# When small weights, expert weights and edge keys of a two-layer metaformer kernel are loaded

## The chip, the cores and the metric

The kernel runs on one core of one Trainium2 chip. The metric is device time in microseconds, the median of three runs. An engine here is one of TensorE (PE, with its weight loads as PEld), VectorE (DVE), ScalarE (ACT), GpSimd (POOL) and SyncE (SP). SP computes nothing: it issues the DMAs between HBM and on-chip memory, in the order of its instructions, and it can wait for semaphores between them.

## The reference

`x` has 256 channels and 64 x 64 positions, which are 4096 tokens. Two layers follow each other, each a convolution block and a feed-forward block with residuals:

```python
# layer 0
x = x + L0_conv(_ln_c(x))      # qkv = w_qkv @ x; 8 heads of 32; q, k l2-normed;
                               # softmax((q k^T) * temperature) v; w_proj @ out
t = t + L0_ffn(_ln_t(t))       # logits = mean(x) @ Wr + br; top 2 of 8 experts for all tokens;
                               # sum of top_w * (gelu(x W1 + b1) W2 + b2); layer norm with gamma, beta
# layer 1
x = x + L1_conv(_ln_c(x))      # h = W1 x + b1; correlation of h with its 5 x 5 neighbours, softmax,
                               # weighted sum; gate = sigmoid(relu(W2 h + b2)); Wout (gate * sum) + bout
t = t + L1_ffn(_ln_t(t))
```

```python
def L1_ffn(x, W_gat, att_src, att_dst, b_gat, ln_gamma, ln_beta, W1, b1, W2, b2, edge_index):
    h = (x @ W_gat).reshape(M, HEADS, NUM_EXPERTS)             # 4 heads, 4 experts
    a_src, a_dst = (h * att_src).sum(-1), (h * att_dst).sum(-1)
    e = leaky_relu(a_src[src] + a_dst[dst], 0.2)               # 1,048,576 edges and self loops
    e_max = segment_max(e, dst)
    ee = exp(e - e_max[dst]); alpha = ee / (segment_sum(ee, dst)[dst] + 1e-16)
    agg = segment_sum(h[src] * alpha, dst) + b_gat
    scores = layernorm(agg, ln_gamma, ln_beta).reshape(M, HEADS, NUM_EXPERTS).mean(1)
    w = softmax(top 2 of scores)
    return sum over ei of g[ei] * (gelu(x @ W1[ei] + b1[ei]) @ W2[ei] + b2[ei])
```

## The kernel before

The program is a straight sequence of stages. Each is a function that opens a block with one instruction stream for each engine; the streams of a block meet only through semaphores, and all engines pass a barrier at its end. So nothing of a stage starts before the last instruction of the stage ahead has ended, DMAs included where SP waits for them. The order within an engine is the order of the code; there is no planner.

In the order of the program, with the time at which each begins in the trace:

- constants and iotas, 0 us;
- `qkv_stage`, about 11 us: x comes in eight chunks of 512 tokens through two buffers. For each chunk PE takes the mean over channels, DVE centres, POOL squares, PE takes the variance, and PE multiplies by wqkv; SP stores k in a scratch tensor and loads it back stacked;
- `attention_stage`, 237 us, the longest;
- `projection_stage`, 1365 us: PE multiplies by wproj into PSUM, DVE adds x, which SP loads again into `residual`;
- `layer_norm_stage` as ln_ffn, 1410 us; `routing_stage`, 1454 us: logits from the token mean, a softmax, the two experts; `expert_stage`, 1462 us, which also sorts out the edges into a scratch tensor of keys; ln_out, 1784 us; ln_conv, 1838 us;
- `conv_in_stage`, 1888 us: h = cw1 x + cb1, the gate, and a padded copy of h in a buffer that POOL clears first;
- `conv_out_stage`, 1921 us: grams of h against its neighbours, a mask that POOL makes with eight selects, softmax, the output product;
- a clearing of semaphores, then ln_graph, 2023 us;
- `node_features_stage`, 2069 us: PE multiplies by w_gat (L1710), ACT copies, PE transposes (L1721). Beside it `ClampedCount` (L1617 to L1670) counts edges: SP loads keys (L1623), DVE makes one-hot rows, and PE multiplies them after its features; DVE then copies the features (L1745), takes the two products with `att`, and SP stores them as `node_scratch` (L1701), which the end of the stage waits for;
- `edge_max_stage`, 2126 us: the edges that are sure to be there (`SureEdges`: keys, a decoding in ten DVE instructions L2048 to L2062, and gathered rows) come first. POOL gathers rows of `node_scratch` by decoded keys (L1812), eight gathers for the first turn, and then reduces the least feature over partitions (L1810); DVE and PE start from there. The dense expert products of layer 1 fill PE's gaps from here on;
- `node_max`, `edge_sum`, `gates` and `gated_sum`, from 2358 us to the end.

A stage loads its own weights at its head. `DenseExperts.load` (L2483 to L2486) is four DMAs, 2 MB each for ew1 and ew2, then eb1 and rows of eb2; in the program before it is called by SP in `node_features_stage`, between the load of w_gat and those of att_src and att_dst, and PE there waits for all three loads (`loaded` at 49). A semaphore made by `Memory.sem` begins at 1, by an increment of SP before the stage, unless told to begin at 0.

## Time and profile before

| | |
|---|---|
| median of three runs | 2805.02 us (2790.83 to 2811.74) |
| the profiled execution | 2803.14 us |
| its span | 2800.3 us |
| PE busy | 2513.5 us, 90% |
| DVE busy | 1849.2 us, 66% |
| ACT busy | 1389.8 us, 50% |
| POOL busy | 261.3 us, 9% |
| bytes moved by DMA | 62.40 MB |
| mean granted clock of PE | 0.95 |

The share of PE is an average over stages that differ much: attention keeps PE busy nearly throughout, while the short stages in the middle have idle time at their heads. In a row of the timeline the figures in front are start and length in microseconds; then engine, line, operation, the tile written and the tiles read, the number of instructions that the row merges, and in brackets how long the engine sat idle before it and what released it. An engine with a q (SPq) is its sequencer, which issues the DMAs; the length is then that of the issue, not of the transfer.

### The profile page before, as it was taken

To read this page: it belongs to the slowest core of one execution; us is meant where nothing else is said; L and a number is where in the kernel's file an instruction comes from. 1 tells how busy PE (TensorE), PEld (TensorE's weight loads), DVE (VectorE), ACT (ScalarE), POOL (GpSimd) and SP (SyncE) were. 2 spreads that over 40 slices of the span, in tenths; PEclk is the share of its full clock that TensorE was granted. 3 is DMA by queue.
4 is the path that set the end of the run, shared out by engine and by line. 5 is a ranking of instruction groups with operands and counts; after the bars stand their busy time and mean duration, and the time that the engine had idled before them with its cause. 6 is when DMAs were issued, how large, how long until landed. Compare 5 with 4: busy or idle time off the path is not lost. (4 is left out here: it accounts for less than half of the span.)

```text
span 2800.3 us, 38771 instructions
## 1 busy us (share of the span) xinstructions
PE 2513.5 (90%) x14444; PEld 1225.0 (44%) x14444; DVE 1849.2 (66%) x3073; ACT 1389.8 (50%) x1575; POOL 261.3 (9%) x248
## 2 busy tenths in 40 slices
PE   6995999999999999999867999787764997999998
PEld 4771222222222222222243555464543775666666
DVE  2554888888888888888448999354643664434663
ACT  1335999999999999999301111004300221223211
POOL 2220000000000000000020000131023212522000
PEclk9998999999999999999888999888986999999999
DMA  1212000000110000000102110000021000000000
GB/s 57 68 45 98 9 9 8 9 9 8 39 39 8 9 8 9 9 8 1 64 19 87 45 45 15 1 3 3 1 70 9 3 2 5 4 2 3 8 23 30
DMA packets 55105, 62.40 MB, mean 22 GB/s; under 512 B 19234, under 2 KB 45090, under 8 KB 54434
## 3 DMA queue, kind: packets, MB, share of 16 engines
q1 hardware_dynamic: 50594, 59.23, 6.7%
q0 software_dynamic: 4352, 1.06, 0.9%
q8 instruction: 98, 1.61, 0.2%
q14 instruction: 61, 0.50, 0.1%
HBM read 42.99 MB, written 17.27 MB: 22 GB/s over the span
## 5 line engine op out<-in xcount | busy, mean ns | idle before, releaser
L607 ACT ACTIVATE program_residual<-attention_s_ps,attention_neg_bound 128x1024 f32<-128x1024 f32 x684 | 712.9, 1117 | 37.1 <-PE attention_s_ps L525 20.6
L525 PE MATMUL attention_s_ps<-attention_q_stack,k_stacks 128*128 128x512 f16 x2048 | 519.9, 382 | 34.2 <-DMA attention_q_stack<-qk_scratch 24.3
L525 PEld LDWEIGHTS attention_s_ps<-attention_q_stack,k_stacks 128*128 128x128 f16 x2048 | 158.3, 98 | 515.6 <-ACT program_residual L607 242.7
L607 ACT ACTIVATE attention_probs<-attention_s_ps,attention_neg_bound 128x1024 f32<-128x1024 f32 x340 | 357.1, 1117 | 18.0 <-PE attention_s_ps L525 9.7
L537 PE MATMUL attention_o_ps<-program_residual,v_all 128*32 128x512 f32 x2736 | 329.0, 598 | 0.0
L631 DVE TENSOR_TENSOR attention_quad_sums<-attention_half_sums 128x1024 f32<-128x1024 f32 x256 | 313.6, 1225 | 8.8
L624 DVE TENSOR_TENSOR attention_half_sums<-program_residual 128x1024 f32<-128x1024 f32 x172 | 204.4, 1220 | 50.6 <-ACT program_residual L607 50.6
L624 DVE TENSOR_TENSOR attention_half_sums<-attention_probs,program_residual 128x1024 f32<-128x1024 f32 x172 | 204.4, 1219 | 42.9 <-ACT program_residual L607 42.9
L624 DVE TENSOR_TENSOR attention_half_sums<-program_residual,attention_probs 128x1024 f32<-128x1024 f32 x168 | 199.6, 1219 | 42.2 <-ACT attention_probs L607 42.2
L537 PE MATMUL attention_o_ps<-attention_probs,v_all 128*32 128x512 f32 x1360 | 163.5, 598 | 0.0
L2545 PE MATMUL dense_hidden_ps<-graph_normed,experts_w_sb 128*128 128x512 f32 x320 | 153.5, 605 | 9.4 <-ACT dense_hidden L2571 8.1
L2555 PE MATMUL dense_y_ps<-experts_w_sb,dense_hidden 128*128 128x256 f32 x640 | 152.8, 383 | 4.7 <-ACT dense_hidden L2571 2.8
L2571 ACT ACTIVATE dense_hidden<-dense_hidden_ps,experts_b_sb 128x512 f32<-128x512 f32 x80 | 54.8, 687 | 205.7 <-PE dense_hidden_ps L2545 205.7
L537 PEld LDWEIGHTS attention_o_ps<-program_residual,v_all 128*32 128x32 f32 x2736 | 71.6, 109 | 174.9 <-issue 170.1
L1161 PE MATMUL expert_hidden_ps<-normed,expert_w_sb 128*128 x256 | 124.8, 616 | 16.0 <-DVE expert_b_sum L1249 12.7
L548 PE MATMUL attention_den_ps<-attention_quad_sums,attention_ones 128*32 128x512 f32 x1024 | 136.4, 605 | 2.0 <-DVE attention_quad_sums L631 2.0
L1181 ACT ACTIVATE expert_hidden<-expert_hidden_ps,expert_b_sb 128x512 f32<-128x512 f32 x64 | 43.1, 686 | 188.3 <-PE expert_hidden_ps L1161 188.2
L2555 PEld LDWEIGHTS dense_y_ps<-experts_w_sb,dense_hidden 128*128 128x128 f32 x640 | 120.4, 192 | 32.9 <-issue 13.0
L808 POOL TENSOR_TENSOR ln_ffn_x_squared<-ln_ffn_x_centred 128x1024 f32<-128x1024 f32 x8 | 15.1, 1892 | 1205.1 <-DVE ln_ffn_x_centred L826 1205.1
L1154 PE MATMUL expert_y_ps<-expert_hidden,expert_w_sb 128*128 128x512 f32 x256 | 117.7, 593 | 0.0
L2661 ACT ACTIVATE dense_hidden<-dense_hidden_ps,experts_b_sb 128x512 f32<-128x512 f32 x48 | 33.0, 687 | 157.4 <-PE dense_hidden_ps L2613 157.4
L2623 PE MATMUL dense_y_ps<-experts_w_sb,dense_hidden 128*128 128x256 f32 x384 | 93.4, 388 | 10.6 <-DVE moe_weighted_fresh L2674 10.2
(447 smaller groups left out, 3250.3 us busy)
## 6 DMA issues: line engine op xcount, KB each, us to landing
k_stacks<-qk_scratch SPq DMA_DIRECT2D x64, 128.0 KB, 2.9
attention_q_stack<-qk_scratch SPq DMA_DIRECT2D x64, 128.0 KB, 2.9
expert_raw<-in_edges SPq DMA_DIRECT2D x16, 512.0 KB, 5.0
qkv_x_in<-in_x SPq DMA_DIRECT2D x8, 512.0 KB, 4.4
qk_scratch<-qkv_k_parts SPq DMA_DIRECT2D x32, 128.0 KB, 2.0
program_residual<-in_x SPq DMA_DIRECT2D x1, 4096.0 KB, 13.5
keys_scratch<-expert_key_chunk SPq DMA_DIRECT2D x8, 512.0 KB, 3.0
experts_w_sb<-in_ew SPq DMA_DIRECT2D x2, 2048.0 KB, 11.5
```

The source lines that it names most:

```text
L525: mm = nc.tensor.matmul(s_ps[:, n % AHEAD, i], kst[:, j, t * P:(t + 1) * P], qst[:, G % 2, j], start=True, stop=True)
L537: mm = nc.tensor.matmul(o_ps[32 * j:32 * j + 32], v_sb[:, G // NCH * J + j, t], slot(U * B + J * odd + j)[:, i], start=t == 0, stop=t == N ...
L548: mm = nc.tensor.matmul(d_ps[32 * j:32 * j + 32], ones[:], quad[:, B % 2, j], start=w == 0, stop=w == BLOCKS - 1, skip_group_check=True)
L607: nc.scalar.activation(slot(n), s_ps[:, n % AHEAD], ACT.Exp, bias=nbias[:, h:h + 1], scale=1.0 / (QS * KS)).then_inc(exp_done, 1)
L624: dve.tensor_tensor(half[:, j], slot(U * B + j), slot(U * B + J + j), ALU.add).then_inc(half_done, 1)
L631: dve.tensor_tensor(quad[:, B % 2, two], half[:, two, 0], half[:, two, 1], ALU.add)\
L1154: mm = nc.tensor.matmul(y_ps[:, b, o], w2[:, q // KF, q % KF, o * P:(o + 1) * P], hid[:, q % 4], start=q == 0, stop=q == 2 * KF - 1)
L1161: mm = nc.tensor.matmul(h_ps[:, q % 2], w1[:, q // KF, k, (q % KF) * P:(q % KF + 1) * P], xn[:, k, bass.ds(n * CH, CH)], start=k == 0, sto ...
L2545: mm = nc.tensor.matmul(x.h_ps[:, u % 2], x.w1[:, e, c, f * P:(f + 1) * P], x.xn[:, c, n * CH:(n + 1) * CH], start=c == 0, stop=c == KC - 1)
L2555: mm = nc.tensor.matmul(x.y_ps[:, j], x.hid[:, u % 4, j * P:(j + 1) * P], x.w2[:, e, f], start=f == 0 and j % 2 == 0, stop=f == 3, skip_gr ...
L2571: nc.scalar.activation(x.hid[:, u % 4], x.h_ps[:, u % 2], ACT.Gelu, bias=x.b1[:, e, f:f + 1])\
L2623: mm = nc.tensor.matmul(x.y_ps[:, j], x.hid[:, u % 4, j * P:(j + 1) * P], x.w2[:, e, f], start=f == 0 and j % 2 == 0, stop=f == 3, skip_gr ...
```

## The change

It has four parts.

1. A class `SmallWeights` holds 14 small weights (wproj, wr, br, gamma, beta, cw1, cw2, cb1, cb2, cwoT, cbo, wgat, att_src, att_dst) for the whole program. SP loads them in the first stage, after it has issued the third chunk of x. In the later stages SP waits for `small.loaded` and increments a semaphore `opened`; the engines that waited for the stage's loads wait for `opened`. In ln_out DVE waits for `small.loaded` itself, and in node_features SP increments `opened` without a wait.
2. In the first stage SP issues the first chunk of x ahead of wqkv and temp, and PE waits for wqkv only after the first mean and variance.
3. `DenseExperts.load` is called by SP in ln_graph instead of in node_features.
4. The keys of the sure edges are loaded by SP and decoded by DVE in node_features instead of in edge_max; the decoding stands after the clamped count and ahead of the copy of the features.

The core of the diff; the stages left out (routing, conv_in, conv_out) change as projection does.

```diff
+class SmallWeights:
+
+    def __init__(self, m):
+        self.wproj = m.sb("wproj_sb", [P, KC, C])
+        self.wr = m.sb("wr_sb", [P, KC, 8])
...
+        self.loaded = m.sem("weights_loaded")
+
+    ALL = 16 * 14 + 1
+
+    def load(self, sp, a):
+        sp.dma_start(self.wproj[:], a["wprojT"].rearrange("(k p) o -> p k o", p=P)).then_inc(self.loaded, 16)
...
@@ qkv_stage
         @block.sync
         def _(sp):
-            sp.dma_start(w[:], w_v).then_inc(w_loaded, 16)
-            sp.dma_start(tb[:], temp.rearrange("(a h) -> a h", a=1).to_broadcast([P, HEADS])).then_inc(t_loaded, 16)
-
...
-            for n in range(2):
-                load_x(n)
+            load_x(0)
+            sp.dma_start(w[:], w_v).then_inc(w_loaded, 16)
+            sp.dma_start(tb[:], temp.rearrange("(a h) -> a h", a=1).to_broadcast([P, HEADS])).then_inc(t_loaded, 16)
+            load_x(1)
             for n in range(NCH):
                 if n + 2 < NCH:
                     sp.wait_ge(centred, n + 2)
                     load_x(n + 2)
+                if n == 0:
+                    small.load(sp, a)
                 if n >= 1:
                     store_k(n - 1)
             store_k(NCH - 1)
...
-            pe.wait_ge(w_loaded, 17)
             mean(0, 0, 0)
             variance(0)
+            pe.wait_ge(w_loaded, 17)
             chunk(0, 0, 0, True, first=True)
@@ projection_stage
-            sp.dma_start(w[:], wprojT.rearrange("(k p) o -> p k o", p=P)).then_inc(w_loaded, 16)
+            sp.wait_ge(small.loaded, SmallWeights.ALL)
+            sp.sem_inc(opened, 1)
             sp.dma_start(res[:], x.rearrange("(k p) n -> p k n", p=P)).then_inc(x_loaded, 16)
...
-            pe.wait_ge(w_loaded, 17)
+            pe.wait_ge(opened, 1)
@@ layer_norm_stage
         if affine is not None:
+            gb = affine.gb
+
+        if loads is not None:
             @block.sync
             def _(sp):
-                for q in range(2):
-                    sp.dma_start(gb[:, q], affine[q]).then_inc(loaded, 16)
+                loads(sp)
...
-                        dve.wait_ge(loaded, 32)
+                        dve.wait_ge(affine.loaded, SmallWeights.ALL)
@@ node_features_stage
-            sp.dma_start(wg[:], a["wgat"].rearrange("(k p) o -> p k o", p=P)).then_inc(loaded, 16)
-            experts.load(sp, a)
-            sp.dma_start(att[:, 0], a["att_src"].rearrange("(a n) -> a n", a=1).to_broadcast([P, 16])).then_inc(loaded, 16)
-            sp.dma_start(att[:, 1], a["att_dst"].rearrange("(a n) -> a n", a=1).to_broadcast([P, 16])).then_inc(loaded, 16)
+            sp.sem_inc(opened, 1)
+            edges_sure.load(sp, keys_dram, plan)
             clamped_count.sync(sp)
             sp.wait_ge(feat_ready, 2)
...
-            pe.wait_ge(loaded, 49)
+            pe.wait_ge(opened, 1)
             h_of(0)
...
             clamped_count.vector(dve)
-            dve.wait_ge(loaded, 49)
+            edges_sure.decode(dve)
             dve.wait_ge(t_ready, NCH + 1)
@@ edge_max_stage
-            edges_sure.decode(dve)
             chain(dve.memset(table[:], 0.0), step, 0)
@@ load_keys
-    if sure is not None:
-        sp.dma_start(sure.keys[:], keys_dram[:, bass.ds(start, 2 * SURE * TURN)]).then_inc(sure.loaded, 16)
@@ SureEdges
+    def load(self, sp, keys_dram, plan):
+        start = sp.value_load(plan[0:1, 2:3], min_val=0, max_val=EC)
+        sp.dma_start(self.keys[:], keys_dram[:, bass.ds(start, self.COLS)]).then_inc(self.loaded, 16)
@@ the program
-            layer_norm_stage(nc, "ln_graph", res, xn, 1e-5, ones_mean, ident)
+            experts = DenseExperts(nc, Memory(nc, gs, "experts"))
+            layer_norm_stage(nc, "ln_graph", res, xn, 1e-5, ones_mean, ident, loads=lambda sp: experts.load(sp, a))
```

The order of the DMAs on SP's queue in the first stage before: wqkv, temp, then chunks of x and stores of k (`qk_scratch`). A row gives the line, the operation, the tile written and the tile read, with the shape.

```order
L136 DMA qkv_wqkv_sb<-in_wqkvT 128x2x768
L137 DMA qkv_temp_all<-in_temp 128x8
L140 DMA qkv_x_in<-in_x 128x2x512 x4
L159 DMA qk_scratch<-qkv_k_parts 128x512 x4
L140 DMA qkv_x_in<-in_x 128x2x512
```

And in the changed kernel, the same queue (the lines of the 14 small loads are L46 to L59; nine of the 14 stand here):

```order
L174 DMA qkv_x_in<-in_x 128x2x512
L198 DMA qkv_wqkv_sb<-in_wqkvT 128x2x768
L199 DMA qkv_temp_all<-in_temp 128x8
L174 DMA qkv_x_in<-in_x 128x2x512 x2
L46 DMA program_wproj_sb<-in_wprojT 128x2x256
L47 DMA program_wr_sb<-in_wr 128x2x8
L48 DMA program_br_sb<-in_br 1x8
...
L57 DMA program_w_gat<-in_wgat 128x2x16
L59 DMA program_att<-in_att_src 128x16
L59 DMA program_att<-in_att_dst 128x16
L174 DMA qkv_x_in<-in_x 128x2x512
L193 DMA qk_scratch<-qkv_k_parts 128x512 x4
```

The first chunk has moved ahead of wqkv and temp, and the small loads stand between the third and the fourth chunk.

SP's queue in node_features before: the loads of the stage with the dense experts among them, then the loads of the count keys in a loop over turns (`program_plan` holds the number of turns), and the store of the features.

```order
L1695 DMA nodes_w_gat<-in_wgat 128x2x16
L2483 DMA experts_w_sb<-in_ew 128x8x512
L2484 DMA experts_w_sb<-in_ew 128x16x256
L2485 DMA experts_b_sb<-in_eb 128x16
L2486 DMA experts_b_rows<-in_eb 128x1024
L1697 DMA nodes_att<-in_att_src 128x16
L1698 DMA nodes_att<-in_att_dst 128x16
L1617 TENSOR_LOAD program_plan
...
L1623 DMA count_keys<-keys_scratch 128x64
...
L1701 DMA node_scratch<-graph_feat 128x32x20
```

In the changed kernel, where L774 ends the block of ln_graph and L1730 opens that of node_features:

```order
L2519 DMA experts_w_sb<-in_ew 128x8x512
L2520 DMA experts_w_sb<-in_ew 128x16x256
L2521 DMA experts_b_sb<-in_eb 128x16
L2522 DMA experts_b_rows<-in_eb 128x1024
L774 UNCONDITIONAL_BRANCH
L1730 UNCONDITIONAL_BRANCH
L2075 TENSOR_LOAD program_plan
...
L2076 DMA edges_keys<-keys_scratch 128x32
L1654 TENSOR_LOAD program_plan
...
L1660 DMA count_keys<-keys_scratch 128x64
```

The expert loads stand in the stage ahead, and a register load and the edge keys stand ahead of the count keys.

DVE at the end of node_features and the head of edge_max before (L1676 ends the one block, L1917 opens the other):

```order
L1670 COPY program_clamped<-count_clamped_ps 128x32
L1745 COPY graph_feat<-nodes_hT_ps 128x32x16
...
L1750 COPY nodes_products<-nodes_products 128x16
L1676 UNCONDITIONAL_BRANCH
L1917 UNCONDITIONAL_BRANCH
...
L2048 TENSOR_SCALAR edges_key_int<-edges_keys 128x32
...
L2062 TENSOR_SCALAR edges_hi<-edges_hi 128x32
L1975 MEMSET graph_table 128x128
```

And in the changed kernel:

```order
L1707 COPY program_clamped<-count_clamped_ps 128x32
L2084 TENSOR_SCALAR edges_key_int<-edges_keys 128x32
...
L2098 TENSOR_SCALAR edges_hi<-edges_hi 128x32
L1780 COPY graph_feat<-nodes_hT_ps 128x32x16
...
L1785 COPY nodes_products<-nodes_products 128x16
...
L2009 MEMSET graph_table 128x128
```

The ten instructions of the decoding stand between the clamped count and the copy of the features.

## Rows read from the trace of the kernel before

**Rows 1.** Windows: stretch, length, busy PE PEld DVE ACT POOL, PEclk, DMA, GB/s

```profile
237.00:1364.00 1127.00, 1112.88 (x7360) 308.60 (x7360) 944.50 (x849) 1060.39 (x1025) 0.00 (x0) 1.00 0.04 12
...
2022.00:2068.50 46.50, 41.92 (x224) 30.93 (x224) 21.03 (x25) 3.40 (x9) 15.14 (x8) 0.85 0.00 1
```

**Rows 2.** Timeline, start of the first stage.

```profile
12.68 0.44 SPq L136 DMA_DIRECT2D qkv_wqkv_sb<-in_wqkvT  x1
...
13.68 24.90 SPq L140 DMA_DIRECT2D qkv_x_in<-in_x  x4
18.51 0.17 DVE L430 TENSOR_SCALAR qkv_qk_scale<-qkv_temp_all 128x8 f32<-128x8 f32 x1 [7.56 <-DMA qkv_temp_all<-in_temp]
...
19.87 3.75 PE L190 MATMUL qkv_mean_ps<-qkv_x_in,program_ones_mean 128*128 128x512 f32 x4 [19.87 <-DMA qkv_x_in<-in_x]
```

**Rows 3.** One line's instructions, the loads of x chunks (L140).

```profile
DMA to landing us min/median/max: 3.6/4.4/6.9
```

**Rows 4.** Timeline, projection.

```profile
1365.02 0.40 SPq L698 DMA_DIRECT2D projection_wproj_sb<-in_wprojT  x1
...
1379.27 2.35 DVE L723 TENSOR_TENSOR program_residual<-program_residual,projection_proj_ps 128x1024 f32 x2 [14.78 <-DMA program_residual<-in_x]
```

**Rows 5.** Timeline, routing.

```profile
1453.97 0.09 DVE L919 TENSOR_SCALAR routing_token_mean<-program_col_sum 128x2 f32<-128x2 f32 x1
...
1455.95 0.25 PE L894 MATMUL routing_logits_ps<-routing_wr_sb,routing_token_mean 128*1 128x8 f32 x4 [3.98 <-DMA routing_br_sb<-in_br]
```

**Rows 6.** Timeline, start of conv_in.

```profile
1887.85 3.95 POOL L1379 MEMSET h_padded<- 128x4624 f32 x1 [8.57 <-POOLq L734]
1888.44 0.38 SPq L1340 DMA_DIRECT2D conv_in_cw_sb<-in_cw1T  x1
...
1891.95 5.79 PE L1358 MATMUL conv_in_h_ps<-conv_normed,conv_in_cw_sb 128*128 128x512 f32 x8 [5.64 <-DMA conv_in_cb_sb<-in_cb]
```

**Rows 7.** Timeline, start of conv_out.

```profile
1921.87 5.43 POOL L1470 TENSOR_SCALAR_AFFINE_SELECT conv_out_mask<-conv_out_mask 64x408 f32<-64x408 f32 x8 [0.16 <-POOL conv_out_mask L1463]
...
1924.35 3.09 PE L1480 MATMUL conv_out_gram_ps<-h_padded,h 128*128 128x408 f32 x4 [5.93 <-DMA conv_out_bout_sb<-in_cbo]
1927.65 1.01 DVE L1545 SCALAR_TENSOR_TENSOR conv_out_scores<-conv_out_gram_ps,conv_out_mask 128x816 f32<-128x816 f32 x1 [8.88 <-PE conv_out_gram_ps L1480]
```

**Rows 8.** Timeline, node_features.

```profile
2069.84 0.38 SPq L1695 DMA_DIRECT2D nodes_w_gat<-in_wgat  x1
...
2087.33 5.29 PE L1710 MATMUL nodes_h_ps<-graph_normed,nodes_w_gat 128*16 128x512 f32 x8 [20.14 <-DMA nodes_att<-in_att_dst]
2087.48 0.20 DVE L1657 TENSOR_SCALAR count_key_int<-count_keys 128x64 int32<-128x64 f32 x1 [16.79 <-DMA count_keys<-keys_scratch]
...
2106.30 0.42 PE L1721 MATMUL nodes_hT_ps<-program_ident,nodes_h_chunk 16*128 16x16 f32 x4 [0.33 <-ACT nodes_h_chunk L1731]
...
2111.74 0.25 DVE L1666 TENSOR_SCALAR program_counts<-program_counts,count_packed_flag 128x64 f32<-128x64 f32 x1 [12.02 <-PE count_hist_counts_ps L1052]
```

**Rows 9.** Timeline, start of edge_max.

```profile
2126.35 0.29 POOL L1803 TENSOR_SCALAR_AFFINE_SELECT emax_lower<-emax_lower 128x128 f32<-128x128 f32 x1
...
2130.31 0.18 DVE L2048 TENSOR_SCALAR edges_key_int<-edges_keys 128x32 int32<-128x32 f32 x1 [13.69 <-DMA edges_keys<-keys_scratch]
...
2131.67 0.18 DVE L2062 TENSOR_SCALAR edges_hi<-edges_hi 128x32 f32<-128x32 f32 x1
...
2132.78 1.29 POOL L1812 DMA_INDIRECT edges_src_rows<-node_scratch,edges_src  x1 [6.14 <-DVE edges_hi L2062]
...
2148.79 0.39 POOL L1810 PARTITION_ALL_REDUCE emax_neg_all<-emax_neg_feat  x1 [5.97 <-issue]
```

**Rows 10.** DMA issues: tile, engine, count, KB each, median us to landing.

```profile
count_keys<-keys_scratch SPq DMA_DIRECT2D x2, 32.0 KB, 5.2
...
nodes_att<-in_att_dst SPq DMA_DIRECT2D x1, 8.0 KB, 6.6
```

**Rows 11.** The page's part on DMA queues: kind, packets, MB, share.

```profile
q8 instruction: 98, 1.61, 0.2%
```

More of the change, by code:

```diff
@@ L78, in _, with qkv_stage @@
                                pattern=[[-1, P]], channel_multiplier=1).then_inc(filled, 1)
-def qkv_stage(nc, x, wqkvT, temp, qk_dram, v_sb, kst, landed, ones_mean, block_ones, ident):
-    x_v = x.rearrange("(k p) n -> p k n", p=P)
-    w_v = wqkvT.rearrange("(k p) o -> p k o", p=P)
+def qkv_stage(nc, a, small, qk_dram, v_sb, kst, landed, ones_mean, block_ones, ident):
+    temp = a["temp"]
+    x_v = a["x"].rearrange("(k p) n -> p k n", p=P)
+    w_v = a["wqkvT"].rearrange("(k p) o -> p k o", p=P)
     TILES = CH // P
@@ L683, in _, with projection_stage @@
             divide(GROUPS - 1)
-def projection_stage(nc, x, wprojT, attn, res):
+def projection_stage(nc, x, small, attn, res):
     with ExitStack() as s:
         m = Memory(nc, s, "projection")
-        w = m.sb("wproj_sb", [P, KC, C])
+        w = small.wproj
         o_ps = m.ps("proj_ps", [P, 2, KC, CH])
-        w_loaded, x_loaded = m.sem("w_loaded"), m.sem("x_loaded")
+        x_loaded = m.sem("x_loaded")
         projected, added = m.sem("projected"), m.sem("added")
+        opened = m.sem("opened", 0)
         block = s.enter_context(nc.Block())
@@ L1371, in step @@
                 mm.then_inc(t_ready, 1)
-            pe.wait_ge(loaded, 65)
+            pe.wait_ge(opened, 1)
             h_of(0, 0)
@@ L1447, in conv_out_stage, with _ @@
         aT_ready, att_ready, o_ready, added = (m.sem(x) for x in ("aT_ready", "att_ready", "o_ready", "added"))
+        opened = m.sem("opened", 0)
         block = s.enter_context(nc.Block())
+        @block.sync
+        def _(sp):
+            sp.wait_ge(small.loaded, SmallWeights.ALL)
+            sp.sem_inc(opened, 1)
         def pipeline(step):
@@ L1453, in pipeline @@
                 step(H // 2, H % 2)
-        @block.sync
-        def _(sp):
-            sp.dma_start(wo[:], a["cwoT"]).then_inc(loaded, 16)
-            sp.dma_start(bo[:], a["cbo"]).then_inc(loaded, 16)
         @block.gpsimd
@@ L1511, in step @@
                     out(n - 1)
-            pe.wait_ge(loaded, 33)
+            pe.wait_ge(opened, 1)
             gram(0)
@@ L1583, in _ @@
             dve.wait_ge(masked, 10)
-            dve.wait_ge(loaded, 33)
+            dve.wait_ge(opened, 1)
             score(0, 0)
@@ L1670, in vector, with node_features_stage @@
         dve.tensor_copy(self.clamped[:], self.o_ps[:]).then_inc(self.copied, 1)
[L1673 removed]
+def node_features_stage(nc, small, edges_sure, xn, feat, adst, node_dram, keys_dram, plan, counts, clamped, ident):
     with ExitStack() as s:
         m = Memory(nc, s, "nodes")
[L1678 to L1679 removed]
+        wg, att = small.wg, small.att
         hc = m.sb("h_chunk", [16, 2, CH])
@@ L1712, in h_of @@
                 mm.then_inc(h_ready, 1)
-            pe.wait_ge(loaded, 49)
+            pe.wait_ge(opened, 1)
             h_of(0)
@@ L2783, in program @@
             gates = g.sb("gates", [P, NT, NE])
-            experts = DenseExperts(nc, Memory(nc, gs, "experts"))
-            node_features_stage(nc, a, experts, xn, feat, adst, node_dram, keys_dram, plan, counts, clamped, ident)
+            edges_sure = SureEdges(Memory(nc, gs, "edges"))
+            node_features_stage(nc, small, edges_sure, xn, feat, adst, node_dram, keys_dram, plan, counts, clamped, ident)
             later = Memory(nc, gs, "dense")
```

96 lines of the change are left out of this document (55 added, 41 removed).

## The prediction

> **What bounds the kernel now.** The profiled execution took 2803.14 us, of which 2800.3 us are its span; the median of the runs shown is 2805.02 us, 1.9 us more. The sum below is made against 2803.14.
>
> I read the windows by stage first. The stages run one after another with a barrier between, so a wait at the head of a stage is paid in full, and one inside it only where it is the last to end. The longest stage, attention, is TensorE's: 1112.88 of 1127.00 us busy at granted clock 1.00, with DMA share 0.04 [rows 1]. No edit falls inside it. So what counts is the heads of the short stages, and there I read the timeline for the first matmul and what released it. Five times it is a DMA that SyncE issued only when the stage opened: x in the first stage [rows 2], br in routing [rows 5], a bias in conv_in [rows 6] and conv_out [rows 7], and, far the longest, att_dst in node_features: 20.14 us of idle time [rows 8]. One POOL wait is of the same kind: the first gather of edge_max waits 6.14 us for decoded keys [rows 9].
>
> **The change, part by part.**
>
> *First chunk in front.* SyncE's first issue is at 12.68 us and x's at 13.68, behind wqkv and temp; x landed for the matmul at 19.87 [rows 2], 6.2 us after its issue. Now x is issued at 12.68 with nothing ahead. Chunks of this line took 3.6 to 6.9 us, median 4.4 [rows 3]: the mean starts between 16.3 and 17.1 instead of 19.87, and I take the middle, -3.2 us. If VectorE waits for temp, which stood at 18.51 when it was second in the queue [rows 2] and is third now, the centring can lose up to about 0.8 of that. Ends: -2.4 and -3.5. wqkv is wanted only after mean, centring, squares and variance, some 10 us later, so its later landing is covered; without that cover it would cost the microsecond by which it is later. The 14 small loads are issued between chunks 2 and 3, each at some 0.4 us like the issues of rows 4 and 6, some 6 us in all; chunk 3 isn't issued until the second chunk is centred, over 10 us on. Cost nothing.
>
> *Projection.* This is not where the stall seems to be. PE waits for wproj, but the stage is set by the residual's x: VectorE starts at 1379.27 on that DMA [rows 4]. It was issued behind wproj's issue (0.40 us plus a gap), and wproj is a sixteenth of its 4 MB, which took nearly 14 us: up to 0.86 us of queue. So -1.0, between -0.4 and -1.2; PE's earlier start only lengthens its next wait.
>
> *Routing.* The token mean is there at 1454.06 (1453.97 + 0.09), the logits start at 1455.95 on br [rows 5]. With 0.2 us to wake PE the gain is -1.5; between -1.2 and -1.7.
>
> *ln_out.* Gamma and beta were wanted 20 us after their issue there: 0.
>
> *conv_in.* PE starts at 1891.95 on the last of four loads, the first of which was issued at 1888.44 [rows 6]. Now one increment takes the place of the four: PE starts about 1888.6, so -3.3 (-2.9 to -3.5). Late next would be POOL's clearing of h_padded, which ends at 1891.80 [rows 6]; the copy into it comes behind half of PE's eight matmuls (2.9 of 5.79 us) and VectorE's bias, so not before 1892.
>
> *conv_out.* PE idles 5.93 us for cbo [rows 7], which invites -2 us or more. But the first score waits for POOL's mask as well, eight selects ending at 1927.30, and starts at 1927.65 [rows 7]. So -0.2, at best -0.35, at worst 0.
>
> *Expert weights into the norm ln_graph.* That stage is 46.50 us long with DMA share 0.00 [rows 1], and the whole queue took from 2069.84 to 2087.33 in node_features [rows 8]. The load fits nearly three times; no engine there waits for a DMA, and SyncE has nothing else to issue. Cost 0, gain counted below; if the cover were gone, up to 17.4 us would come back.
>
> *node_features.* Without the queue PE starts at once when the stage opens, about 2069.9 in place of 2087.33: -17.4 us. What is late next? PE's feature phase runs 19.4 us, 2087.33 to 2106.72, and the histogram follows. VectorE's one-hots for it began at 2087.48, also held by a load behind the queue, and were done 12.02 us before 2111.74, at 2099.72 [rows 8]: 12.24 us of work. The keys would be issued at about 2072.1 (my estimate: behind two register loads of some 1 us and one issue), and they landed 5.2 us after their issue [rows 10]; that puts the one-hots' end near 2089.5, PE's phase ends near 2089.3: level, so 0 to 0.5 us lost. One step is added on VectorE's path: the decoding of the edge keys, ten instructions from 2130.31 to 2131.85, 1.54 us [rows 9], now before the feature copy. The load of these keys is one more SyncE issue and register load ahead of the count keys, already in the 2072.1. Sum -17.4 + 1.54 = -15.9. The first eight matmuls took 5.29 us; in conv_in eight took 5.79 [rows 6], and at the full clock they cannot take less than half. Ends -15.0 and -18.5.
>
> *edge_max.* The first gather at 2132.78 waited for the last decoding step, which ended 2131.85; POOL was free from 2126.64 (2126.35 + 0.29) [rows 9]. Now it starts at 2126.95 to 2127.6: -5.4, between -5.0 and -5.9. Behind it come seven gathers, a gap of 5.97 us, and the reduction at 2148.79 that releases VectorE and PE [rows 9]; the gap belongs to POOL and moves along. The keys of the next turn are wanted only behind that reduction.
>
> Sum: -3.2 - 1.0 - 1.5 - 3.3 - 0.2 - 15.9 - 5.4 = -30.5, so 2803.14 - 30.5 = 2772.6; I say **2773**. The ends add to -26.9 and -34.6: 2768.5 to 2776.2.
>
> **The rivals.**
>
> *A load that disturbs the norm.* Instruction blocks come by DMA too: 98 packets of 16.4 KB [rows 11], one in about 29 us of span, so one or two in ln_graph. A load of a few KB behind the experts landed 6.6 us after its issue [rows 10], where in conv_in all four were issued and landed in 3.5 us [rows 6]. If each block is held up by 3.1 to 6.6 us and an engine stands for it, 3 to 13 us come back: 2776 to 2786. For it: every engine of the norm is in one tight chain. Against it: blocks have their own queue. The Trainium skill, DMA: Bandwidth & Descriptors, section Queues, rings and completion order, has each DMA engine take turns between queue rows packet by packet; by that rule a block waits for a packet, not for the queue, the price is near 0, and this rival falls. The row of the late att_dst can't decide, since that load sat in the same queue as the experts.
>
> *The keys become the wait of node_features.* If count keys land late, or POOL and SyncE open slower than read, VectorE's one-hots set the stage and 6 to 10 us of the 15.9 stay: 2779 to 2783. The two ends at 2089.3 and 2089.5 speak for it, the idle queue against it.
>
> *The first stage gives nothing.* The small loads are mostly pieces of a few bytes for each partition; if they hold up chunk 3 or the k stores, the 3.2 us go and 1 to 3 more: 2776 to 2779.
>
> *Slower, by the clock.* Attention has 1112.88 us of PE work at granted clock 1.00 [rows 1]. If the throttle took it down there, each 0.01 of mean clock costs about 11 us; from 0.97 on it outweighs the gain of 30.5, and at 0.95, 56 us, the kernel is about 1% slower: 2829. Nothing in the change touches that stage but its start.
>
> *It doesn't do what it says.* The waits on the small loads are on loads that ended 1300 us earlier; an extra hop over SyncE at each head could eat the small gains, 9.2 us, not the 21 of the last two steps: 2782.
>
> **How the numbers follow.** Forecast 0.60, the disturbed norm 0.13, the keys 0.12, the first stage 0.08, the extra hop 0.04, slower 0.03. A difference of 1%, 28 us, is about what a measurement of this kernel can tell from no change; against 2805.02 the line is at 2777.0. The forecast lies only 4 us under it, and the runs shown spread over 21 us. Of the forecast's 0.60 I put 0.50 under the line, of the others 0.06: faster 0.56, same 0.41, slower 0.03. The forecast's ends with some 6 us for the median's own scatter give 2762; at the top the range takes in the first two rivals and ends at 2786.
>
> **What would show it.** PE's first matmul of node_features within 3 us of the norm's last, in place of 20.14 idle; the norm still 46.5 us long; the first gather right behind POOL's select; conv_in's idle 5.64 down to about 2.3, while conv_out's first score keeps its distance from the stage's start; the first mean at 16.3 to 17.1; projection's add about 1 us earlier in its stage. It would be wrong if the norm grew, if VectorE's one-hots ended well after PE's feature phase, or if attention's granted clock moved.

## The result and the profile after

The changed kernel took 2754.36 us (median of four runs, 2749.42 to 2759.16), the kernel before 2797.93 us in the same session (four runs, 2789.80 to 2811.74). The ratio is 0.9846 [0.9814, 0.9878]: 1.5% faster, more than the 1% at which the prediction drew its line, and 7.6 us under the predicted range. The profiled execution took 2759.16 us.

The page of the changed kernel, span and busy times:

```profile
span 2757.3 us, 38775 instructions
PE 2503.9 (91%) x14444; PEld 1215.9 (44%) x14444; DVE 1849.6 (67%) x3073; ACT 1388.6 (50%) x1575; POOL 260.6 (9%) x248
```

PE is 9.6 us less busy, though the change removes no matmul. That is the first sign of something beside the edits: the same matmuls took less time, and the mean granted clock of this execution is 0.955, where the profiled execution of the kernel before had 0.950. The idle time that the prediction counted on went too. Here are the heads of the stages it spoke of, on the timeline of the changed kernel:

```profile
12.43 0.44 SPq L174 DMA_DIRECT2D qkv_x_in<-in_x  x1
...
16.25 3.46 PE L228 MATMUL qkv_mean_ps<-qkv_x_in,program_ones_mean 128*128 128x512 f32 x4 [16.25 <-DMA qkv_x_in<-in_x]
20.05 0.17 DVE L468 TENSOR_SCALAR qkv_qk_scale<-qkv_temp_all 128x8 f32<-128x8 f32 x1 [9.36 <-DMA qkv_temp_all<-in_temp]
...
20.28 1.29 DVE L409 TENSOR_TENSOR qkv_x_centred<-qkv_x_in,qkv_mean_ps 128x512 f32<-128x512 f32 x2
...
1360.17 0.40 SPq L739 DMA_DIRECT2D program_residual<-in_x  x1
...
1373.82 2.35 DVE L763 TENSOR_TENSOR program_residual<-program_residual,projection_proj_ps 128x1024 f32 x2 [14.19 <-DMA program_residual<-in_x]
...
1448.62 0.25 PE L935 MATMUL routing_logits_ps<-program_wr_sb,routing_token_mean 128*1 128x8 f32 x4 [2.29 <-SPq L928]
...
1871.79 5.40 PE L1395 MATMUL conv_in_h_ps<-conv_normed,program_cw_sb 128*128 128x512 f32 x8 [2.12 <-SPq L1380]
...
1901.58 3.09 PE L1517 MATMUL conv_out_gram_ps<-h_padded,h 128*128 128x408 f32 x4 [3.72 <-SPq L1490]
1906.78 1.01 DVE L1582 SCALAR_TENSOR_TENSOR conv_out_scores<-conv_out_gram_ps,conv_out_mask 128x816 f32<-128x816 f32 x1 [8.56 <-POOL conv_out_mask L1507]
```

Against [rows 2] the first mean starts at 16.25 instead of 19.87. VectorE's wait for temp ends at 20.05, just ahead of the centring at 20.28. The mean had ended at 19.71, and before the centring began 0.12 us behind the mean, so the third place in the queue cost some 0.45 us in this execution. In routing and conv_in the releaser in brackets is no longer a DMA but SyncE's increment, and conv_in's idle time is 2.12 instead of 5.64 [rows 6]. In conv_out PE also starts earlier in its stage, but the first score now names POOL's mask as its releaser: what was said to be late next is.

node_features and edge_max, same view:

```profile
2051.54 5.30 PE L1745 MATMUL nodes_h_ps<-graph_normed,program_w_gat 128*16 128x512 f32 x6 [2.63 <-SPq L1732]
2055.27 0.20 DVE L1694 TENSOR_SCALAR count_key_int<-count_keys 128x64 int32<-128x64 f32 x1 [2.86 <-DMA count_keys<-keys_scratch]
...
2071.53 0.42 PE L1756 MATMUL nodes_hT_ps<-program_ident,nodes_h_chunk 16*128 16x16 f32 x4 [0.33 <-ACT nodes_h_chunk L1766]
...
2077.00 0.25 DVE L1703 TENSOR_SCALAR program_counts<-program_counts,count_packed_flag 128x64 f32<-128x64 f32 x1 [9.50 <-PE count_hist_counts_ps L1093]
2078.09 0.17 DVE L2084 TENSOR_SCALAR edges_key_int<-edges_keys 128x32 int32<-128x32 f32 x1
...
2083.48 0.38 SPq L1736 DMA_DIRECT2D node_scratch<-graph_feat  x1
...
2093.21 1.29 POOL L1847 DMA_INDIRECT edges_src_rows<-node_scratch,edges_src  x1 [0.57 <-POOL emax_lower L1838]
...
2109.19 0.39 POOL L1845 PARTITION_ALL_REDUCE emax_neg_all<-emax_neg_feat  x1 [5.94 <-issue]
2110.34 2.08 PE L1874 MATMUL emax_dst_rows_ps<-program_ident,emax_columns 128*128 128x128 f32 x8 [32.41 <-DVE emax_columns L1964]
```

PE waits 2.63 us where it waited 20.14 [rows 8]. VectorE's histogram rows began at 2055.27 and were done 9.50 us before 2077.00, at 2067.5, while PE's transposes ran to 2071.95: the keys are not the wait. The first gather comes 0.57 us after POOL's own select, where it waited 6.14 for the decoding [rows 9]. The 5.94 us ahead of the reduction moved along, as said.

That keys and PE's phase would be level, as the prediction had it, did not come: the one-hots have 4.4 us to spare. The prediction took 5.2 us from issue to landing of the count keys [rows 10], but that was the time behind the expert queue. The keys' landing in the changed kernel, and the issue of a small load behind the experts in the kernel before:

```profile
DMA to landing us min/median/max: 1.7/1.7/1.7
```

```profile
2071.40 7.96 SPq L2485 DMA_DIRECT2D experts_b_sb<-in_eb  x1
```

In the kernel before SyncE stood 7.96 us in that one issue, so what came behind it was issued late as well as landed late.

So each mechanism is seen. But the profiled pair differs by 43.98 us where 30.5 were forecast. Stage lengths, worked out from the first instruction of each stage (the first stage from its first DMA issue to attention's first matmul), tell where the rest is (us; A and B are the first pair, the others repeats and experiments, told below):

```
            before  before  after  after  after  small_ experts_ x_     experts_
             (A)    again    (B)   again  third   only    only   first   behind
first stage 225.11  221.99 221.37 217.99 219.03  221.79  222.06  222.42  216.99
projection   47.09   45.29  46.01  45.77  45.68   46.00   46.18   45.84   45.67
routing       8.74    8.87   7.04   7.04   7.05    7.05    8.89    8.81    7.05
ln_out       54.93   52.99  51.19  51.02  51.04   51.53   58.26   51.24   55.44
ln_conv      49.22   49.41  43.07  42.94  42.54   43.05   48.86   43.08   49.14
conv_in      33.42   33.45  29.50  27.81  30.63   29.50   32.74   33.45   29.51
ln_graph     44.79   44.79  47.41  44.79  46.05   47.43   51.27   44.80   47.43
node_feat.   57.33   56.16  41.61  40.38  41.25   45.95   42.82   56.54   41.35
edge_max    232.89  232.67 227.82 227.53 227.99  232.16  232.68  232.86  227.90
span        2800.3  2794.6 2757.3 2747.4 2760.9  2770.5  2789.1  2790.8  2769.2
```

From A to B the seven stages that the change touches give 31.6 us. The other 11.4 us are in stages whose computing instructions and their order are the same (only ln_out loses two loads and ln_graph gains four): ln_conv alone is 6.15 us shorter. The windows of that stage in the kernel before (whole, then ten microseconds of it) and in the changed kernel; the third figure from the right is the granted clock:

```profile
1838.63:1887.85 49.22, 45.52 (x224) 34.83 (x224) 21.02 (x25) 2.11 (x8) 15.10 (x8) 0.80 0.00 1
1847.63:1857.63 10.00, 10.00 (x32) 7.18 (x31) 2.80 (x4) 0.27 (x2) 1.89 (x1) 0.54 0.00 0
```

```profile
1828.14:1871.21 43.07, 39.36 (x224) 29.85 (x224) 21.02 (x25) 2.10 (x8) 15.10 (x8) 0.92 0.00 1
1837.14:1847.14 10.00, 10.00 (x59) 7.37 (x59) 5.28 (x7) 0.79 (x3) 3.78 (x2) 1.00 0.00 0
```

Both have 224 matmuls, and VectorE's 21.02 us are equal to the hundredth. What differs is PE: in the same ten microseconds it is busy all the time in both, but at 0.54, close to the lower level of 1.2 GHz, it gets through 32 matmuls, and at 1.00 through 59.

### The profile page after: what moved, and what is told of

The parts are those of the page before. It is cut to its first block and busy times, and to the rows that moved or that the text cites. A ratio compares the mean times of both kernels' runs of the same rounds, so it can differ in the third digit from the quotient of the medians.

```text
span 2757.3 us, 38775 instructions
## 1 busy us (share of the span) xinstructions
PE 2503.9 (91%) x14444; PEld 1215.9 (44%) x14444; DVE 1849.6 (67%) x3073; ACT 1388.6 (50%) x1575; POOL 260.6 (9%) x248
## 5 line engine op out<-in xcount | busy, mean ns | idle before, releaser
L2581 PE MATMUL dense_hidden_ps<-graph_normed,experts_w_sb 128*128 128x512 f32 x320 | 152.5, 602 | 10.1 <-ACT dense_hidden L2607 8.8
```

Source lines behind the costliest of these rows:

```text
L2581: mm = nc.tensor.matmul(x.h_ps[:, u % 2], x.w1[:, e, c, f * P:(f + 1) * P], x.xn[:, c, n * CH:(n + 1) * CH], start=c == 0, stop=c == KC - 1)
```

## The experiments

Theories for the extra 11 us: **(edit)** the change moves the phase of PE's work and so lifts the clock of the norms for good; **(scatter)** the norms' clock differs from one execution to the next, and the pair compared happened to fall on two sides. Rival to the whole: the parts do not give what the sum says.

### The same two kernels again

No edit.

> The kernel before, unchanged, profiled a second time. Theory of the clock: the 12 us that the change gained over the sum of its terms come from stretches in which TensorE's granted clock happened to be at its lower level in the first profile (norms ln_out and ln_conv, the last stage), and the same program meets them elsewhere the next time; so at least one of ln_out (54.9 us then), ln_conv (49.2) and ln_graph (44.8) differs by over 2 us in this profile, while stages set by DMA or VectorE repeat within 0.3 us (node_features 57.3). Theory of the edit: these stages are as long again, within 1 us, and only an edit shortens them. Ratio to itself 1.00 within 0.005.

> The changed kernel, profiled a second time. Theory of the clock: node_features 41.6 us, conv_in 29.5 and the first stage again within 0.5 us, but ln_out (51.2), ln_conv (43.1) or ln_graph (47.4) move by over 2 us in at least one; the ratio over more rounds comes nearer to 0.989 (the sum of the terms, 31 us) than the 0.9846 measured first. Theory of the edit: 51.2, 43.1 and 47.4 again, ratio 0.9846 again.

Measured: before against before 1.0004 [0.9977, 1.0031] (2796.38 us), after 0.9864 [0.9825, 0.9904] (2756.85 us, six runs from 2749.16 to 2774.06). One and the same kernel spreads over 25 us in one session. The profile of before came with ln_out 1.94 us and the first stage 3.12 us shorter than A, the profile of after with ln_graph 2.62 us shorter than B. So stages scatter without any edit, and more of them than expected: node_features of before moved by 1.17 us, where 0.3 were expected, and of the changed kernel's stages that were to repeat within 0.5 us, node_features moved by 1.23, conv_in by 1.69 and the first stage by 3.38. ln_conv stood at 49 and 43 again, which kept the edit theory alive for that one norm.

That the scatter goes with TensorE's clock is seen in the whole times too. Over 74 runs of the kernel before in the sessions of the experiments, time and mean granted clock run against each other (correlation -0.91): the shortest took 2781.82 us at 0.954, the longest 2815.13 at 0.943.

### Small weights alone, experts alone

small_only is the change without its parts 2 to 4; one of the places, against the changed kernel:

```diff
@@ node_features_stage
             sp.sem_inc(opened, 1)
-            edges_sure.load(sp, keys_dram, plan)
+            experts.load(sp, a)
             clamped_count.sync(sp)
```

experts_only is the kernel before with the expert load in the norm (two of the places):

```diff
             sp.dma_start(wg[:], ...).then_inc(loaded, 16)
-            experts.load(sp, a)
@@ main
-            layer_norm_stage(nc, "ln_graph", res, xn, 1e-5, ones_mean, ident)
+            layer_norm_stage(nc, "ln_graph", res, xn, 1e-5, ones_mean, ident, loads=lambda sp: experts.load(sp, a))
```

> Only the 14 small weights are loaded in the first stage; x order, expert load and edge keys as before. Expected by stage against the profile before: first stage 0, projection -1.0, routing -1.5, conv_in -3.5, conv_out -0.3; node_features: PE starts at once, but the count keys still wait behind the experts, so VectorE's one-hots set it and it goes from 57.3 to about 48.7, -8.6. Sum -15: about 0.9947. Theory of the clock: ln_out and ln_conv fall anywhere between 43 and 55 us. Theory of the edit (the small weights' new place shortens these norms): ln_out 51 and ln_conv 43, 10 us more, about 0.991.

> Only the load of the dense experts is moved into ln_graph. node_features: PE waits for w_gat and att, alone in the queue now, about 3 us after their issue, so -14.5 (57.3 to about 43). If the load disturbs the norm, ln_graph is 2.6 us longer than the 44.8 before, as in the changed kernel (47.4), whatever the clock; by the theory of the clock its length goes by the stretches at the lower granted clock in it, not by the load. Sum -12 to -15: about 0.995.

Measured: small_only 0.9945 [0.9916, 0.9974] (2779.79 us), experts_only 0.9930 [0.9904, 0.9957] (2777.84 us). They shorten node_features by 10.5 and 13.7 us against the median of 56.5 us without either edit, most of the same 15: both take att_dst out from behind the experts. What each leaves is seen on its timeline. small_only:

```profile
2068.63 0.20 DVE L1694 TENSOR_SCALAR count_key_int<-count_keys 128x64 int32<-128x64 f32 x1 [15.67 <-DMA count_keys<-keys_scratch]
```

experts_only:

```profile
2078.64 5.24 PE L1714 MATMUL nodes_h_ps<-graph_normed,nodes_w_gat 128*16 128x512 f32 x8 [6.56 <-DMA nodes_att<-in_att_dst]
```

With the experts still ahead of the count keys VectorE waits 15.67 us for those: this is the keys rival, come true for this kernel and not for the change. With only the experts moved PE waits for its own loads, 6.56 us. For node_features in small_only 48.7 us were expected; it took 45.95.

ln_graph bears on the disturbed norm. The windows of that stage in the changed kernel, which loads 4 MB there, and in small_only, which loads nothing:

```profile
2003.05:2050.46 47.41, 44.95 (x224) 32.82 (x224) 21.03 (x25) 3.39 (x9) 15.14 (x8) 0.79 0.31 100
```

```profile
2003.58:2051.01 47.43, 44.96 (x224) 32.84 (x224) 21.02 (x25) 3.39 (x9) 15.14 (x8) 0.79 0.00 1
```

DMA share 0.31 against 0.00, and the lengths are 0.02 us apart at the same clock. And after_again, with the load, has 44.79, the value of both profiles of before, without it. experts_only, with the load, has the longest, 51.27 us; whole, then ten microseconds of it:

```profile
2022.36:2073.63 51.27, 48.23 (x224) 36.09 (x224) 21.03 (x25) 3.39 (x9) 15.14 (x8) 0.75 0.27 93
2030.00:2040.00 10.00, 10.00 (x40) 7.93 (x40) 1.58 (x3) 1.81 (x3) 3.63 (x2) 0.54 0.71 257
```

PE is busy there too, at the lower clock, and its waits in this norm name POOL, not a DMA. The traces also hold the rival's own case, an instruction block fetched beside the load. In the changed kernel the experts' packets run from 2004.09 to 2019.32, and a block of 16.4 KB starts at 2017.94, 14.94 us into the norm, and takes 0.98 us; in the kernel before, without a load, a block starts 14.62 us into the norm and takes 0.93. In the six profiles with a block inside the load it takes 0.97 to 1.39 us, in five without a load 0.93 to 1.15. So at equal clock the load costs the norm nothing, and a block is held up by some tenths at most; in that form the rival fell. The rule cited from the Trainium skill, DMA: Bandwidth & Descriptors, section Queues, rings and completion order, has a block wait for a packet and not for the queue; the trace agrees, with 0.98 against 0.93 us for the block. Whether the load makes the lower clock in this norm likelier is not settled: seven profiles with it lie between 44.8 and 51.3 us (median 47.4), five without it and without filler between 44.8 and 47.4 (median 44.8).

### One edit far from the norms, and one that moves the load

x_first is the kernel before with part 2 alone; experts_behind is the change with the load behind the keys in node_features:

```diff
+            load_x(0)
             sp.dma_start(w[:], w_v).then_inc(w_loaded, 16)
             sp.dma_start(tb[:], ...).then_inc(t_loaded, 16)
-            for n in range(2):
-                load_x(n)
+            load_x(1)
```

```diff
@@ node_features_stage
             clamped_count.sync(sp)
+            experts.load(sp, a)
             sp.wait_ge(feat_ready, 2)
```

> The kernel before with only the first chunk of x issued ahead of wqkv and temp. Predicted term: first stage 3.2 us shorter than the same clock gives without it, so 218.0 to 218.8 against 222.0 (or 221.5 to 222 against 225.1, where the first profile had it). Rival: the gain is lost before the stage ends, 222.0 again. All later stages as before; ratio 0.9988.

> The changed kernel with the load of the dense experts taken out of the norm and issued in node_features behind the count keys. By the mechanism predicted (the att loads and keys were stuck behind that queue, and the weights aren't used before edge_max) node_features is 40.4 to 41.6 us as in the changed kernel, and the total the same within what the clock moves, ratio 0.986. Rival, that the load disturbs whatever stage it lies in: node_features 1 to 3 us longer, since the feature store then waits behind 4.5 MB or the one-hots slow down, and ln_graph 44.8 for sure.

Measured: x_first 1.0003 [0.9980, 1.0026] (2793.45 us), experts_behind 0.9897 [0.9860, 0.9933] (2766.61 us, runs from 2749 to 2777). Windows of ln_conv in x_first:

```profile
1837.42:1880.50 43.08, 39.41 (x224) 29.90 (x224) 21.03 (x25) 2.10 (x8) 15.10 (x9) 0.92 0.00 1
```

and in experts_behind:

```profile
1834.08:1883.22 49.14, 45.42 (x224) 34.66 (x224) 21.02 (x25) 2.11 (x8) 15.10 (x8) 0.80 0.00 1
```

The short norm comes without the moved weights and the long one with them. So the weights are not what sets ln_conv, and the edit theory fell in that form. A weaker form stands: of the twelve profiles without filler, ln_conv took about 49 us in all three kernels that leave the first stage as it was (before twice, experts_only), and in one of the nine that edit it; the other eight took about 43. The scatter also reaches ln_ffn, which the table leaves out: 43.0 us in A, 47.4 in x_first and 49.7 in experts_behind, at granted clocks of 0.92, 0.82 and 0.79.

Two things more. experts_behind keeps node_features at 41.35: once the small weights and the keys are ahead of the load, where it stands does not matter there. And x_first gained nothing in its own stage, where 218.0 to 218.8 us were expected, though the mean starts at 16.59; the rival that the expectation names came. Its window from 33 to 60 us:

```profile
33.00:60.00 27.00, 27.00 (x120) 19.69 (x119) 13.29 (x29) 8.03 (x17) 6.01 (x5) 0.81 0.07 20
```

PE is busy all of it at a granted clock of 0.81, where that stretch had 0.94 in A and B and 0.99 and 1.00 in their repeats, and the stage came out at 222.42 us. The loss by the clock is read from this one profile.

### Matmuls in the gaps of the norms

If low clock follows idle PE, extra matmuls into scratch PSUM in the gaps should level the norms. Both kernels got the same addition: 42 behind the expert stage's histogram, 5 in each norm behind the second mean, 16 behind its pipeline.

```diff
+        fill_ps = m.ps("fill_ps", [P, P])
...
+            def fill(count):
+                for _ in range(count):
+                    nc.tensor.matmul(fill_ps[:], ones_mean[:], ident[:], start=True, stop=True)
...
-            pipeline(mean, variance, spread_out)
+            pipeline(first, variance, spread_out)
+            fill(16)
```

> The kernel before, with matmuls on constants, written to a spare PSUM bank that nobody reads, put into PE's gaps: 42 after the last expert matmul, 5 behind the second mean of each norm, 16 behind the last matmul of each norm. They feed nothing. Theory of the clock: what made ln_out (53 to 55 us) and ln_conv (49) longer in the kernel before than in the changed one (51, 43) is TensorE's lower clock after gaps, so here both come down to the changed kernel's lengths or below (at most 51 and 43.5), with the granted clock at 1.00 through the middle of each norm: about 8 to 12 us less than before, ratio 0.996. Theory of the edit: ln_conv stays at 49, since nothing of the weights is moved.

> The changed kernel with the same extra matmuls. Theory of the clock: norms as long as in warm_before within 0.5 us, so that the two warm kernels differ by the terms of the sum alone, 31 us; ln_graph at most 44.8; 2745 to 2750 us, ratio 0.984, with a narrower spread of runs. Theory of the edit: the norms stay 51, 43, 45 to 47, and the warm kernels differ by 36 us or more.

Measured: warm_before 1.0004 [0.9987, 1.0021] (2793.33 us), warm_after 0.9889 [0.9863, 0.9915] (2761.40 us, runs 4.4 us apart). The norms of the two were to agree within 0.5 us and did not: ln_out was 51.69 and 54.86, ln_conv 45.27 and 43.58. The whole time did not fall either, but saving and cost are mixed in it: ln_ffn, at 0.92 with and without filler, grew from 43.0 to 45.3 us by the filler itself. So what sends the clock down there is not settled by it. The runs did scatter less: standard deviations of 4.5 and 1.7 us, against 8.2 and 8.7 without filler. The difference of this pair, whose matmuls are equal, is 31.9 us by the medians and 32.8 by the means (standard error 1.5), some 2 to 3 us above the sum of the terms.

### Third repeat, the keys undone, and two further steps

no_keys undoes part 4. features_first lets VectorE copy the features before it closes the count; reduce_early also moves the reduction of the least feature from edge_max to node_features, with VectorE's two instructions ahead of it and the one behind it, which are not shown:

```diff
             clamped_count.vector(dve)
-            edges_sure.decode(dve)
             dve.wait_ge(t_ready, NCH + 1)
...
             dve.tensor_copy(prod[:, 0:1], prod[:, 1:2]).then_inc(feat_ready, 1)
+            clamped_count.vector_close(dve)
+            edges_sure.decode(dve)
```

```diff
@@ node_features_stage, on top of features_first
             clamped_count.gpsimd(pool)
+            pool.wait_ge(shift_in, 2)
+            pool.partition_all_reduce(fall[:], fneg[:], P, RMAX).then_inc(shift_out, 1)
@@ edge_max_stage
             for n in range(2 * SURE):
-                if n == 1:
-                    pool.wait_ge(shift_in, 2)
-                    pool.partition_all_reduce(fall[:], fneg[:], P, RMAX).then_inc(shift_out, 1)
```

> The changed kernel once more, beside the kernels of this group. Theory of the clock: over more runs the ratio to before comes to between 0.985 and 0.989 (the stages that an edit touches gave 31.5 us, the rest is the clock), and at least one norm differs by over 2 us from one of the two profiles so far (ln_out 51, ln_conv 43, ln_graph 47 and 45). Theory of the edit, already weak: 51 and 43 a third time.

> The changed kernel with load and decoding of the sure edge keys put back into edge_max. Predicted terms, undone: edge_max 5.4 us longer (227.6 back to about 232.8, the first gather waiting for the decoding again), node_features 1.5 us shorter (40.4 to 41.6 down to 38.9 to 40.1). Net 3.9 us slower than the changed kernel. Rival: the decoding was hidden in node_features and nothing is given back there: 5 us slower.

> The changed kernel with VectorE's order in node_features turned: it copies the features and takes the products as soon as PE's transposes are there, and only then closes the count and decodes the edge keys, which the store of the features (8 us) hides. In the changed kernel's trace the store is issued 33.0 us after the stage opens, 11.5 us after PE's last transpose; the copy and its products take 3.8 us. Expected: store issued about 26 us in, node_features 7 us shorter (about 34), 2750 us or less. Rival: the decoding and the count end later than the store, or PE's histogram is held up, and less than 3 us are gained.

> features_first, with the reduction of the least feature over partitions moved from between POOL's gathers in edge_max into node_features, where POOL is idle. In the changed kernel's trace POOL stands 5.94 us before that reduction. If the gap belongs to the reduction (POOL getting ready for it), it is hidden behind the feature store and edge_max is about 4 us shorter (227.6 to 223.6), since PE then waits only for the gathered rows. Rival: the gap belongs to the gathers ahead of it and stands there still, edge_max 227 again. Total 2746 or less by the first, 2750 by the second.

Measured against the kernel before (2795.96 us): after_third 0.9896 [0.9866, 0.9925] (2768.91 us), no_keys 0.9882 [0.9849, 0.9915] (2761.21), features_first 0.9872 [0.9847, 0.9897] (2760.57), reduce_early 0.9816 [0.9785, 0.9847] (2747.23). The whole times of the first three can't be told apart: no_keys was to be 3.9 us slower than the changed kernel, features_first was to take 2750 us or less. ln_out and ln_conv of after_third were 51.04 and 42.54, a third time near 51 and 43, as the edit theory had it. The stages can be told apart:

```
             after_third  no_keys  features_first  reduce_early
node_feat.      41.25      39.70       33.85          33.86
edge_max       227.99     233.03      228.23         222.59
```

Without the keys edge_max is 5.0 us longer and node_features 1.55 shorter, near the 5.4 and 1.54 of the prediction; but node_features of the changed kernel varies by 1.23 us over its three profiles, so the 1.55 is no better known than that. no_keys:

```profile
2093.97 1.29 POOL L1845 DMA_INDIRECT edges_src_rows<-node_scratch,edges_src  x1 [5.85 <-DVE edges_hi L2099]
```

features_first, where the store no longer waits for the count:

```profile
2068.74 0.69 DVE L1782 COPY graph_feat<-nodes_hT_ps 128x512 f32<-128x512 f32 x1 [4.30 <-PE nodes_hT_ps L1759]
...
2072.57 0.38 SPq L1739 DMA_DIRECT2D node_scratch<-graph_feat  x1
...
2098.33 0.39 POOL L1849 PARTITION_ALL_REDUCE emax_neg_all<-emax_neg_feat  x1 [6.03 <-issue]
```

The store and the latency of its landing cover the count's close and the decoding: the stage is 7.4 us shorter, and the 1.54 us that the decoding cost became free. reduce_early:

```profile
2075.29 0.39 POOL L1734 PARTITION_ALL_REDUCE graph_neg_all<-graph_neg_feat  x1 [25.74 <-DVE graph_neg_feat L1792]
...
2095.99 0.18 DVE L1969 COPY emax_columns<-edges_dst 128x8 f32<-128x8 f32 x1 [7.21 <-DMA edges_src_rows<-node_scratch,edges_src]
2096.45 2.08 PE L1880 MATMUL emax_dst_rows_ps<-program_ident,emax_columns 128*128 128x128 f32 x8 [19.64 <-DVE emax_columns L1970]
```

The 6 us ahead of the reduction are gone from the path: it follows VectorE's last step within 0.13 us, and in edge_max VectorE is left waiting for the gathered rows only. edge_max is 5.4 us shorter than in after_third. This version beats both kernels: 21.7 us under after_third in the same session, of which the two stages give 12.8; the rest lies in stages that it doesn't touch and in the draw of the runs.

## Why the prediction was wrong where it was

**The terms.** Medians of the profiles with an edit against those without it; the time of a stage depends on clock and landing as well, so some tenths are uncertain:

| term | predicted | measured |
|---|---|---|
| first stage | -3.2 | -3.2 (222.06 to 218.8) |
| projection | -1.0 | -0.1 |
| routing | -1.5 | -1.75 |
| conv_in | -3.3 | -3.95 |
| conv_out | -0.2 | -0.36 |
| ln_graph | 0 | 0 at equal clock |
| node_features | -15.9 | -15.2 |
| edge_max | -5.4 | -5.0 |
| sum | -30.5 | -29.6 |

*Projection missed.* The term took wproj's 0.86 us of queue off the residual's landing. Across all profiles the 4 MB landed 12.8 to 13.7 us after their issue with wproj ahead or not: the scatter of the transfer is as large as the term. VectorE's add began 14.20 us into the stage by the median with wproj ahead and 13.62 without, but the medians of the stage are 46.1 and 46.0. A is the one high value, 47.09. *Routing:* the prediction's own row gives 1.89 us, and less 0.2 for PE that is 1.7, not the 1.5 of the sum; in the changed kernel PE starts 0.19 us behind the token mean. *First stage:* from the first issue to the first centring it is 7.4 to 7.9 us with the edit and 11.0 to 11.3 without, but the median hides that x_first lost the gain again. *node_features:* PE's idle time fell by 17.51 us, as forecast, and the decoding cost its 1.5; beside them PE's feature phase took 20.4 us in place of 19.4, at a granted clock of 0.87 in place of 0.91. *conv_in:* PE starts 0.58 us after the block in place of 4.1 us, and its first eight matmuls took 5.40 instead of 5.79 us. The conv_out trap was read rightly: 5.93 us of idle PE gave 0.36.

**The step that failed** is the base and its scatter: "The sum below is made against 2803.14", and "some 6 us for the median's own scatter". The stages that no edit touches were taken to be as long as in that one execution, though the runs shown spread over 21 us. Over the 66 runs of the kernel before that stand beside the changed kernel and the experiments, its median is 2793.0 us (2782 to 2815, standard deviation 8.2), so the profiled execution was a long one, and its long ln_out, first stage and projection were in the sum's base. 2793.0 - 30.5 is 2762.5. The changed kernel over 16 runs has a median of 2758.8 us; the first four fell 4.4 us lower. So of the 18.2 us between 2772.6 and 2754.4 some 10.1 are the base, 4.4 the draw of the four runs, 3.7 are left.

**What is left open.** The means over these runs differ by 34.1 us, the terms add to 29.6. With standard deviations of 8.2 and 8.7 the difference is known to some 2.4 us (one standard error), so the 4.5 left over are 1.9 of those: chance can make them, and so can an effect of the change. That the change makes the high clock in the norms likelier is not shown and not excluded; the count of ln_conv's lengths and the pair with filler speak for a few us of it, the long norms of experts_behind against it. Why the clock falls in one execution and not in the next no run here shows.

**The rivals.** The disturbed norm fell as far as the load itself goes (0.02 us at equal clock). The keys did not set the stage (2067.5 against 2071.95) but do in small_only. The first stage lost nothing to the small loads: 221.79 us in small_only, 221.99 in before again. Attention kept its clock: from its first matmul to the head of projection it took 1126.4 to 1128.4 us in every profile, at granted clocks of 0.99 to 1.00. The hop over SyncE is within the 0.58 us of conv_in's head.

## What to carry to other kernels

A barrier stage that loads its own few kilobytes pays a transfer's latency at its head each time; hoist such loads, put nothing long ahead of a short load in the same queue, and look at what else the stage waits for before counting the gain. Then order an engine's work by who waits for it: work that nobody needs yet belongs behind the instruction that releases a store. And make the sum against the median of many runs: one profiled execution is a draw, and the scatter of stages that the change doesn't touch belongs in the range.

## What was not expected of the hardware

The granted clock in a norm goes to 0.54 for ten microseconds in which PE is busy for all ten, and the same 224 matmuls take 43 or 49 us by it (51 to 58 in ln_out); with matmuls put in the gaps two kernels still differed by 3.17 us in ln_out and 1.69 in ln_conv. A small load's issue kept SyncE 7.96 us behind two loads of 2 MB. Ahead of the reduction on POOL stand 5.94, 5.97 and 6.03 us behind a run of gathers, and none is seen when it runs before them; POOL had then been idle for 25.74 us, so the gap may be hidden in that. The Trainium skill, GPSIMD Engine Reference, section 2.1 Instruction dispatch, states that the first call to a freshly loaded kernel pays about 6 us for code without a visible instruction; the size agrees with these rows, but no run here shows that this is the cause.
